# Causal mask of the transposed scores inside the free contraction rows of their products

### What does this kernel compute?

```python
k, q, v = proj(W_key), proj(W_query), proj(W_value)          # (8, 16 heads, 512, 16), each * 256 ** -0.5
scores = jnp.einsum('bhqd,bhkd->bhqk', q, k) * hd ** (-0.5)
scores = jnp.where(causal, scores, -jnp.inf)
weight = jax.nn.softmax(scores, axis=-1)
out = jnp.einsum('bhqk,bhkd->bhqd', weight, v)
```

### What was edited?

The 30 contraction rows of the `turned` products that carried nothing (98 to 127) now hold a mask on the diagonal block: with a diagonal tile, all 128 rows are contracted. For keys and queries within a block of 128, three neighbouring positions share one row; row 98 + r gets powers of two at query positions 3r, 3r + 1, 3r + 2 (2^60, 2^8, 2^-44) and negative ones at key positions 3r + 1, 3r + 2 (-2^14 at the latter, -2^-38 at the former) and -2^66 at all later keys. That masks the first 90 query columns of the block. The last 38 columns keep the identity product. The score product of a key block is split in two, the diagonal 128 columns with 128 rows and the rest with 98 rows; key block 3 has no rest. The factor 2^-10 of the exponential moves into the query weights. The rows are filled once, in the recurrence.

```diff
+RUN = 3
+EDGE = RUN * (P - KM)
+Q_STEP = [2.0 ** (60 - 52 * i) for i in range(RUN)]
+K_STEP = [2.0 ** (52 * i - 90) for i in range(RUN)]
+K_PAST = 2.0 ** 66
...
+            g_.memset(q_steps[:, :], 0.0).then_inc(const, 1)
+            g_.memset(k_steps[:, :], 0.0).then_inc(const, 1)
...
+            for i in range(RUN):
+                if i:
+                    pool.wait_ge(steps, 2 * i)
+                g_.affine_select(out=q_steps[:, :], in_=q_steps[:, :], compare_op=ALU.not_equal, fill=Q_STEP[i],
+                                 base=RUN * KM - i, pattern=[[1, P]], channel_multiplier=-RUN).then_inc(steps, 1)
+                if i == 0:
+                    g_.affine_select(out=k_steps[:, :], in_=k_steps[:, :], compare_op=ALU.is_ge, fill=-K_PAST,
+                                     base=RUN - 1 - RUN * KM, pattern=[[-1, P]], channel_multiplier=RUN
+                                     ).then_inc(steps, 1)
+                else:
+                    g_.affine_select(out=k_steps[:, :], in_=k_steps[:, :], compare_op=ALU.not_equal, fill=-K_STEP[i],
+                                     base=RUN * KM - i, pattern=[[1, P]], channel_multiplier=-RUN
+                                     ).then_inc(steps, 1)
...
             def turned_tile(h, kt, bank, at, first):
 
-                w = T - kt * P
-                pe.matmul(PS[:, bank, at:at + w], K6[0:KM, h, kt * P:(kt + 1) * P],
-                          Q6[0:KM, h, kt * P:T], start=first, stop=False)
+                k, q, w = kt * P, (kt + 1) * P, T - (kt + 1) * P
+                pe.matmul(PS[:, bank, at:at + P], K6[:, h, k:q], Q6[:, h, k:q], start=first, stop=False)
+                if w:
+                    pe.matmul(PS[:, bank, at + P:at + P + w], K6[0:KM, h, k:q], Q6[0:KM, h, q:T],
+                              start=False, stop=False)
...
-                pe.matmul(edge, identb[:, :], negmask_t[:, :].unsqueeze(1).to_broadcast([P, n, P]),
+                pe.matmul(edge[:, :, EDGE:], identb[:, :],
+                          negmask_t[:, EDGE:].unsqueeze(1).to_broadcast([P, n, P - EDGE]),
                           start=False, stop=True).then_inc(t_mm.sem, 1)
...
-                                  ACT.Exp, scale=SCORE_SCALE).then_inc(t_e.sem, 1)
+                                  ACT.Exp).then_inc(t_e.sem, 1)
...
-            v_.memset(K6[KS:P, :, :], 1.0).then_inc(init, 1)
+            dve.wait_ge(steps, 2 * RUN)
+            v_.memset(k_steps[KS:KM, :], 1.0).then_inc(init, 1)
+            dve.wait_ge(init, 7)
+            v_.tensor_copy(K6[KS:P, :, :].rearrange("p h (i k) -> p (h i) k", k=P),
+                           k_steps[KS:P, :].unsqueeze(1).to_broadcast([P - KS, H * NT, P])).then_inc(init, 1)
             v_.memset(wmt[:, :, :], 0.0).then_inc(init, 1)
             with dve.Fori(B // 2, B - 2) as it:
                 for n in range(2):
                     half(it, n, 1)
+            v_.tensor_copy(Q6[KS:P, :, :].rearrange("p h (i q) -> p (h i) q", q=P),
+                           q_steps[KS:P, :].unsqueeze(1).to_broadcast([P - KS, H * NT, P])).then_inc(init, 1)
             half(B - 2, 0, 1)
 
             dve.wait_ge(ld_b, 16 * len(loads_b))
             for n in range(2):
-                v_.tensor_copy(w_qk[:, n].rearrange("p k (d h) -> p k d h", h=H),
-                               QF[:, n, :].rearrange("p (k h d) -> p k d h", k=KT, h=H)).then_inc(w_p, 1)
+                v_.tensor_scalar(w_qk[:, n].rearrange("p k (d h) -> p k d h", h=H),
+                                 QF[:, n, :].rearrange("p (k h d) -> p k d h", k=KT, h=H), SCORE_SCALE if n == 0 else 1.0,
+                                 None, ALU.mult).then_inc(w_p, 1)
```

More of the change, by code:

```diff
@@ L100, in two_layers @@
         negmask_t = sb("negmask_t", [P, P], BF16)
+        q_steps = sb("q_steps", [P, P], BF16)
+        k_steps = sb("k_steps", [P, P], BF16)
         halves = sb("halves", [P, 2 * NT])
@@ L212, in two_layers @@
         const = sem("const")
+        steps = sem("steps")
         init = sem("init")
@@ L615, in _ @@
                     allow_small_or_imprecise_dtypes=True).then_inc(const, 1)
-            pool.wait_ge(const, 10)
+            pool.wait_ge(const, 12)
             g_.affine_select(out=ident[:, :], in_=ident[:, :], compare_op=ALU.not_equal, fill=1.0, base=0,
@@ L624, in _ @@
                              pattern=[[1, P]], channel_multiplier=-1).then_inc(const, 1)
-            pool.wait_ge(const, 13)
+            pool.wait_ge(const, 15)
             g_.tensor_copy(identb[:, :], ident[:, :]).then_inc(const, 1)
+            for i in range(RUN):
[11 more added lines that the diff above has]
+                                     ).then_inc(steps, 1)
             for i in range(B):
@@ L805, in _ @@
             pe.wait_ge(ld_in, 16 * len(loads_in))
-            pe.wait_ge(const, 14)
+            pe.wait_ge(const, 16)
             def turn_rows(bank, rows_of, done):
@@ L1286, in _ @@
             pe.wait_ge(f_e, 2)
-            pe.wait_ge(init, 8)
+            pe.wait_ge(init, 10)
             distance(0)
@@ L1599, in stage3 @@
                 stage(b, 3, side)
-            act.wait_ge(init, 8)
+            act.wait_ge(init, 10)
             def early_square(n):
```

### Where does the old version spend its time?

One profiled execution on the slowest core, in us unless ns is written; L12 is line 12 of the kernel. 1 busy time (PEld: TensorE's weight loads), 2 busy tenths in 40 slices (PEclk: granted clock), 3 DMA queues, 4 the chain that ended last, 5 costly groups with the idle time before them and its releaser, 6 DMA issues.

```text
span 1054.9 us, 20171 instructions
## 1 busy us (share of the span) xinstructions
PE 1005.0 (95%) x6554; PEld 687.8 (65%) x6554; DVE 504.5 (48%) x1167; ACT 508.1 (48%) x1378; POOL 192.3 (18%) x225
## 2 busy tenths in 40 slices
PE   6999999999999997999999999999999999999985
PEld 3677777777778773665764765765665665666653
DVE  5032113312124455565665665665665566566541
ACT  3344444444444332465465465465465465454433
POOL 5020111101001023213213213213204204200000
PEclk9999999999999998999999999999999999999999
DMA  8422111103100155341451451451352263234110
GB/s 255 151 70 70 59 50 57 54 31 117 52 30 31 54 164 103 101 121 32 145 145 30 132 158 30 112 167 40 93 179 48 71 190 58 71 99 92 32 41 21
DMA packets 68024, 93.79 MB, mean 89 GB/s; under 512 B 11920, under 2 KB 54416, under 8 KB 67984
## 3 DMA queue, kind: packets, MB, share of 16 engines
q1 hardware_dynamic: 61568, 88.44, 29.9%
q10 hardware_dynamic: 6416, 4.85, 1.5%
HBM read 59.41 MB, written 33.59 MB: 88 GB/s over the span
## 4 chain that ended last, share of the span: by engine, by line
PE 84%; DVE 5%; ACT 3%; issue 2%; ACTq 1%; DMA 1%; POOL 0%; DVEq 0%; POOLq 0%
PE PS L887 26%; PE PS L1168 7%; PE PS L1065 6%; PE PS L1117 6%; PE PS L1098 5%; PE PS L1133 5%; PE PS L874 4%; PE PS L1031 3%; PE PS L1199 3%; PE PS L1052 3%; DVE nm L1969 3%; PE PS L1010 2%; PE PS L1119 2%; PE PS L1155 2%; PE PS L1177 1%
## 5 line engine op out<-in xcount | busy, mean ns | idle before, releaser
L887 PE MATMUL PS<-arena 128*128 128x256 f32 x1024 | 314.0, 421 | 0.0
L1969 DVE TENSOR_REDUCE nm<-PS 128x1 f32<-128x512 f32 (+3 forms) x352 | 207.2, 635 | 93.1 <-PE PS L1119 93.0
L1519 ACT ACTIVATE arena<-PS 128x512 f32<-128x512 f32 x256 | 152.1, 600 | 168.7 <-PE PS L1155 168.4
L1365 ACT ACTIVATE arena<-PS 64x8 f32<-64x8 f32 x512 | 88.1, 172 | 193.3 <-PE PS L874 189.9
L874 PEld LDWEIGHTS PS<-arena 128*72 128x72 f32 x1024 | 129.0, 141 | 69.9 <-ACT arena L1365 6.8
L887 PEld LDWEIGHTS PS<-arena 128*128 128x128 f32 x1024 | 155.5, 192 | 0.0
L1133 PE MATMUL PS<-Q,K 98*128 98x512 bf16 (+3 forms) x512 | 120.5, 301 | 8.3 <-ACT arena L1519 4.6
L874 PE MATMUL PS<-arena 128*72 128x8 f32 x1024 | 122.2, 191 | 0.0
L1117 PE MATMUL PS<-K,Q 96*128 96x256 bf16 (+3 forms) x512 | 114.1, 306 | 6.4 <-DMA K<-qk_d 4.6
L1739 DVE SCALAR_TENSOR_TENSOR arena<-arena 128x512 f32<-128x512 f32 x16 | 11.1, 694 | 224.3 <-ACT arena L1376 224.3
L1119 PE MATMUL PS<-negmask,identb 128*128 128x128 bf16 (+2 forms) x352 | 87.4, 248 | 0.0
(11 more groups left out here) (233 smaller groups left out, 1293.8 us busy)
## 6 DMA issues: line engine op xcount, KB each, us to landing
qk_d<-QB SPq DMA_DIRECT2D x21, 512.0 KB, 3.1
Q<-qk_d SPq DMA_DIRECT2D x32, 192.0 KB, 3.8
K<-qk_d SPq DMA_DIRECT2D x31, 192.0 KB, 4.2
gt_d<-arena SPq DMA_DIRECT2D x16, 256.0 KB, 2.5
wx_d<-arena SPq DMA_DIRECT2D x16, 256.0 KB, 2.4
XT<-xt_d SPq DMA_DIRECT2D x8, 512.0 KB, 4.2
GT<-gt_d SPq DMA_DIRECT2D x8, 512.0 KB, 5.8
WX<-wx_d SPq DMA_DIRECT2D x8, 512.0 KB, 6.6
```

Source lines behind the costliest of these rows:

```text
L887: mm = pe.matmul(o, lhs, rhs, start=first, stop=last, skip_group_check=True)
L1365: s_.activation(HB[0:ST, nxt], PS[0:ST, 7, 0:B], ACT.Tanh).then_inc(c_h.sem, 1)
L1519: s_.activation(PR[:, g % 2, j, at:at + T], PS[:, bank, :], ACT.Exp, scale=SCORE_SCALE).then_inc(t_e.sem, 1)
L1969: v_.tensor_reduce(nm[:, g, h:h + n, i], PS[:, u % 3, 0:n * (i + 1) * P].rearrange("p (n w) -> p n w", n=n), AX.X, ALU.max, negate=True).t ...
```

### How fast was the old version?

| | before |
|---|---|
| median of 3 runs | 1057.14 us (1056.68 to 1058.02) |
| profiled execution: time, span | 1056.73 us, 1054.9 us |
| busy TensorE (matmul), VectorE, ScalarE | 1005.0, 504.5, 508.1 us |
| score products of `turned` (L1133), busy | 120.5 us, 512 products |
| mask products of `turned` (L1155), busy | 80.7 us, 320 products |
| mask products of `scores` (L1119), busy | 87.4 us, 352 products |
| idle of TensorE just before L1133 | 8.3 us |

### What was predicted before the run?

The prediction took the kernel after the recurrence as bound by TensorE's matmul stream: narrower identity products gain 9.6 to 19 us, taken as about 12, less a quarter lost to waits, leaving 9 us: 1048 us, range 1041 to 1056.

### Faster or slower?

Run time stayed within half a per cent, down by 0.38%.

The changed kernel took 1053.01 us (median of 20 runs, 1048.51 to 1058.09) against 1056.80 us (20 runs, 1054.73 to 1059.26): the ratio is 0.9962, 95% interval 0.9949 to 0.9974. By the medians the gain is 3.8 us. The profiled execution has a span of 1052.8 us.

A forecast was written before the change was run, and what follows sets the result against it.

The forecast's parts named there:

- the attention is bound by TensorE's stream: After the recurrence, TensorE's matmul stream sets the time: the chain of waits is 84% TensorE, 5% VectorE, 3% ScalarE.
- a split piece of 128 columns or more costs nothing extra: Score products: a piece at least 128 columns wide pays for its own weight load; columns stay 2560.
- the new constants fit into idle time: Two memsets and six selects, about 2.1 us, fit GpSimd's idle 3.35 us; VectorE's fills lie where it waits.
- a narrow identity product would take 0.057 us: Mask's identity products: 0.057 us each as upper bound, saving 0.15 us for two heads, 64 times, 9.6 us.
- a quarter of the gain at the stream, 3 us, is lost to waits: Of about 12 us gained at TensorE's stream, waits for exponentials and maxima take a quarter; 9 us remain.
- the clock stays as it was: Unstated assumption about TensorE's granted clock; the prediction has no term for it.
- The strongest way to slower: Unhidden weight loads: 384 extra and 320 narrow products cost 0.03 us more each, 21 us, giving 1066 us; slower 0.10.

### Why was the prediction right in direction and wrong in size?

The forecast was 1048 us, 9 us faster, in a range of 1041 to 1056. Measured were 1053.01 against 1056.80 us, ratio 0.9962 (0.9949 to 0.9974): faster by 3.8 us, within the range but less than half of the gain.

The main cause of the gain is the width of the mask's identity products. With them narrow and the score products left whole (a kernel that leaves a part of the mask out) it took 1053.83 us, 0.9969 of before; with the score products split and the identity products wide it took 1057.49 us, 0.9993. The main causes that the gain is small are that about three fifths of the columns taken away shortened nothing, most of them because they stood in front of a wait or of an fp32 weight load, and that TensorE's clock fell more often. In what follows a unit is the transposed scores of one PSUM bank, which end in one identity product; a batch row has 40.

- **That the attention is bound by TensorE's stream, that a split piece of 128 columns or more costs nothing extra, and that the new constants fit into idle time: right, near enough.** The split alone measured no difference in time; in its trace a batch row of 80.6 us was 0.1 us longer. 512 columns took 0.22 us whole or in two pieces. GpSimd's wait ahead of its first statistics shrank from 3.35 to 1.22 us, and they still began at 7.57 us; the first unit of the attention started at 413.6 us against 413.4.
- **That a narrow identity product would take 0.057 us, held by weight loads: too high.** It took 0.029 us with 38 columns and 0.034 with 76. The columns taken away are worth 0.30 us of the stream for two heads, 19.2 us in all; the sum had taken 12. By itself this error would have made the forecast too small.
- **That a quarter of the gain at the stream, 3 us, is lost to waits: a step that failed.** The distances between units at full clock shrank by 0.97 us in a batch row and not by 2.40 us, so about three fifths, 11.4 us in eight rows, were lost. Of the missing 1.43 us, 0.75 lie in 11 of the 40 units, behind which TensorE waits for an exponential, a maximum or a remainder anyway. With the wide products put back in just these 11 units (5.4 us of columns), the distances of ten stayed the same within 0.01 us, and the kernel took 1049.98 us, 0.9943 of before (0.9924 to 0.9961). A further 0.39 us lie in seven units in front of fp32 products: the fp32 weight load of 0.19 us ran under the 256 columns ahead of it, and 76 columns do not cover it (eight fp32 products took 1.97 us instead of 1.89); behind 128 columns a part of it was open before the change already (1.94 us), and with 38 a little more is (1.97). From the start of the identity product to that of the second fp32 product it is 0.33 us at each of the four widths. With the order within a unit changed so that the widest product comes last, the fp32 products behind 256 or 384 columns took 1.89 us, the seven units shrank by 0.54 us in a batch row, more than the 0.39 they had lost, and the kernel took 1050.45 us, 0.9937 of before (0.9922 to 0.9951). The remaining 0.29 us lie in the 22 other units, 0.18 of them in three, and were not tested.
- **That the clock stays as it was: this was not in the sum, and it is the other step that failed.** At full clock the eight batch rows gained 8 x 0.97 = 7.8 us. That this is near the 9 us of the forecast is in part luck, as the width of the narrow products and the share lost to waits were both wrong and nearly cancel. What took 7.8 down further is the clock, as far as is known. In the profiled execution of the changed kernel batch rows 3 and 7 had a stretch of 3.4 us at half clock; they took 81.10 and 79.47 us against 80.58 and 79.05, so they grew by 0.5 and 0.4 us where their neighbours shrank by about 1. That makes about 1.45 us for each stretch. With two more (one in the last batch row, one behind it) an estimate is 5.8 us, which leaves 2.0 of the 7.8; the span of this execution fell by 2.1 us.
- **The strongest way to slower, that the extra and the narrow products would each leave 0.03 us of a load uncovered, priced at 21 us: did not happen in that size.** Loads did come uncovered, but only fp32 ones in seven of 40 units, for 3.1 us in all.

Over all runs the changed kernel had a mean granted clock of 0.9876, the kernel before 0.990 (42 runs made with the experiments). At 0.87 us for each 0.001 (20 runs, correlation -0.94) this is about 2 us. With the 11 wide products back the mean was 0.9901, with unused products in one wait of stage 1 it was 0.9913, and the half-clock stretches behind that wait were gone from both profiled executions. So an identity product that only fills a wait is of use: where it was kept, the clock fell less often.

The sum as it is now known: 19.2 us of columns, less 6.0 (waits, eight batch rows), 3.1 (fp32 loads) and 2.3 (others) leaves 7.8; less 2 for the clock, nearly 6. Measured are 3.8 by the medians. In the one profiled execution the sum closes as told above; for the medians the difference of 2 us stays open. A part of it may be that the kernel before took 1057.3 to 1058.0 us in its later runs and 1056.80 in these.

### What carries over to other kernels?

A column taken from TensorE is worth something only where TensorE does not reach a wait next. Ask this of each place, by comparing where the next group starts with where its operands are ready, and leave the work where it is if a wait follows: here it cost nothing, and the mean granted clock was 0.9901 with it and 0.9876 without.

Look at what stands behind a product that is made narrow. A product covers the weight load of the next one. Here 76 columns (0.034 us) covered a bf16 load of 0.10 us but left 0.08 us of an fp32 load of 0.19 us open, which 256 columns (0.112 us) covered. Putting the widest product of a group last gave 0.54 us in a batch row here.

Where two kernels differ by less than half a per cent, compare their granted clocks too.

### What was not expected of the hardware?

- With less work on TensorE its clock fell more often. A stage 1 ended in both kernels with a short wait and sixteen products of 32 columns. Before the change the profiled execution had no half-clock stretch between 450 and 1000 us; after it there were two, of about 3.4 us each, at 615 and 936 us, each 2 to 3 us after that wait. In the first seven batch rows, the profiled executions of all three kernels with narrow identity products ahead of this wait and nothing put into it (the changed one, the one with a wide product last in each unit, the one with the score products whole) had two or three such stretches behind it; the four others (the kernel before, the split alone, the 11 wide products back, unused products in the wait) had none there. That is one profiled execution of each, and why the clock fell in one batch row and not in the next stays open. The runs vary: with the same program the mean clock went from 0.982 to 0.992 and the time from 1058.1 to 1048.5 us.
- Two products of 256 fp32 columns put into a wait of 0.4 us made the unit 0.28 us longer, and only 0.09 us came back in a later one.
